# Shared experts ahead of the routing's counts, expert weights behind x, a token table built by two engines

## The chip, the core and the metric

The kernel runs on one core of a Trainium2 chip: TensorE (PE; PEld are its weight loads), VectorE (DVE), ScalarE (ACT), GpSimd (POOL) and SyncE (SP), with their own instruction queues, one SBUF, eight banks of PSUM and sixteen DMA engines. The metric is the device time of one execution in microseconds; the median of three runs counts.

## The reference

One transformer layer with pre-normalization, 4096 tokens (2 x 2048) of 256 numbers, in fp32. The attention half is unchanged here. The second half is a mixture of experts, of which each token takes two of 16, with two shared experts that all tokens take:

```python
x = x + attention(_layernorm(x), Wq, Wk, Wv, Wg, Wo, q_gain, lambda_param)
xf = _layernorm(x).reshape(-1, 256)
weights, idx = gate(xf, gate_w, gate_b)      # softmax over 16; best 2 of 4 groups, then best 2
y = sum over the two experts e of a token: weight * ((silu(xf @ We1[e] + be1[e]) * (xf @ We3[e] + be3[e])) @ We2[e] + be2[e])
z = (silu(xf @ ws1 + bs1) * (xf @ ws3 + bs3)) @ ws2 + bs2      # the shared experts, 2 x 128 wide
out = x + y + z
```

## The kernel before

The kernel is written engine by engine: each stage is a function with a block in which every engine has its own program, and hand-placed semaphores order them. A stage ends with a barrier of all engines. The stages are `project` and `attend` (to about 1192 us of the trace), `finish` (to 1281), `route` (to 1345), `experts` (to 1487) and `combine` (to the end).

W is an SBUF tile of 128 x 18 x 770 fp32 that holds the weights and biases of the 16 experts and, as entries 16 and 17, of the two shared ones. Before its load, `project` and `attend` use its space for other things. The load is one DMA of 6.9 MB that SP issues at the end of `attend` (L495).

`finish` goes over eight blocks of 512 tokens: it transposes the attention's output (L882), multiplies it with w_o (L890), adds it to x (L840), normalizes (L845 to L860), writes the normalized rows to DRAM as `xn_rows` (GpSimd, L773, out of one buffer `f_xn` that VectorE may fill again when the write has landed), transposes them into `XT` (L899, L799) and computes the gate's logits (L908). SP first loads three constants (L761: w_o, the identity, gate_w), for all of which TensorE waits ahead of its first transpose, and then the blocks of x one after the other (L763, L765).

`route` is a chain of small VectorE instructions over all 4096 tokens. The first part (L1044 to L1088) chooses two experts for each token. TensorE then counts the tokens of each expert (L1140) and ranks each token within its expert (L1143, L1147), VectorE reads counts (L1097) and ranks (L1109) and computes a slot for each pair of token and expert; slots are sorted by expert, and each expert is filled up to tiles of 128 slots, 80 tiles in all. The token table (L1118 to L1123 and L1154) turns that around: for each of 64 groups of 128 pairs VectorE writes one row of two parts, a one-hot of the slot's column in its tile (128 wide) and one of its tile times the token's number (80 wide), and TensorE multiplies the two and sums over the groups. The rows lie in a ring of 32 buffers. At last VectorE computes the expert of each tile (L1127 to L1129) and casts the table (L1132).

`experts` gathers the rows of each tile (GpSimd, L1206), puts them through its expert and writes `sorted_y`. `combine` computes the shared experts for the eight blocks: up (L1432), silu on ScalarE (L1378), the gated product on VectorE (L1395), down (L1443), and adds them and a bias to X (L1403, L1407). For each block GpSimd gathers the two routed results of each token, 8 gathers of 128 rows for a block (L1366); VectorE multiplies them by their weights and adds them (L1415), 8 instructions for a block in two groups, and SP writes the block out (L1357). VectorE takes a block in this order: bias, y of the shared experts, the gated products of the next block, then the gathered rows.

## Time and profile before

| | us |
|---|---|
| median of 3 runs (1584.96 to 1587.26) | 1585.23 |
| the profiled execution | 1585.77 |
| its span in the trace | 1583.9 |
| TensorE busy, share | 1244.9, 79% |
| ScalarE busy, share | 1225.3, 77% |
| VectorE busy, share | 609.1, 38% |
| GpSimd busy, share | 180.3, 11% |
| mean granted clock of TensorE, of 1 | 0.937 |

Busy times are sums over stages with different limits; ScalarE's share is nearly all from `attend`. What a change in one stage is worth must be read from that stage's stretch. Times in the trace are microseconds from the start of the span. A granted clock of 1.00 is 2.4 GHz, 0.50 is 1.2 GHz. A busy TensorE is not one at its peak: its weight loads and the lower clock count as busy too.

### The profile page before, as it was taken

What the parts mean: (1) busy time and instruction counts of PE and PEld (TensorE: products, weight loads), DVE (VectorE), ACT (ScalarE), POOL (GpSimd) and SP (SyncE); (2) the same over time, 40 slices, a digit from 0 to 9 for tenths busy, and PEclk for the clock granted to TensorE, in tenths of its full rate; (3) what the DMA queues carried; (4) which work ended last, traced back from release to release, by engine and by line L of the source; (5) the groups of instructions that cost most, each with busy time, mean ns of one, the idle gap of its engine ahead of it and who ended that gap; (6) DMA issues with size and microseconds to landing.
All of it is one profiled execution on the core that took longest, in us unless ns stands there. A gap on an engine that the chain in (4) does not pass through costs nothing. (4 is left out here: it accounts for less than half of the span.)

```text
span 1583.9 us, 27285 instructions
## 1 busy us (share of the span) xinstructions
PE 1244.9 (79%) x9888; PEld 549.7 (35%) x9888; DVE 609.1 (38%) x1580; ACT 1225.3 (77%) x1476; POOL 180.3 (11%) x176
## 2 busy tenths in 40 slices
PE   4555388888888888888888888888884937999997
PEld 2333132222222222232222222222223827888654
DVE  4766273322221211155332222112112679566376
ACT  1433399999999999999999999999992610788411
POOL 3112000000000000000000000000000000555475
PEclk9977599999999999999999999999996955899999
DMA  4454342222232330023142233023007320455544
GB/s 138 136 182 146 127 128 70 65 54 54 57 75 57 67 67 2 27 77 106 59 107 54 54 67 67 19 49 67 1 13 256 106 89 1 142 159 157 113 141 143
DMA packets 78743, 138.65 MB, mean 88 GB/s; under 512 B 19888, under 2 KB 43952, under 8 KB 76464
## 3 DMA queue, kind: packets, MB, share of 16 engines
q1 hardware_dynamic: 65168, 112.91, 24.9%
q0 software_dynamic: 8064, 23.08, 5.5%
q10 hardware_dynamic: 5408, 1.26, 0.4%
q8 instruction: 68, 1.11, 0.3%
q14 instruction: 35, 0.29, 0.1%
HBM read 97.35 MB, written 39.85 MB: 87 GB/s over the span
## 5 line engine op out<-in xcount | busy, mean ns | idle before, releaser
L522 ACT ACTIVATE a_probs<-psum 128x1024 f32<-128x1024 f32 x1088 | 999.2, 1130 | 2.6 <-PE psum L655 2.4
L680 PE MATMUL psum<-a_probs,V 128*32 128x512 f32 (+3 forms) x5120 | 582.0, 540 | 2.9 <-DVE a_probs L564 2.6
L564 DVE TENSOR_TENSOR a_probs<-a_probs,a_cap 128x256 f32<-128x256 f32 x512 | 198.9, 423 | 645.0 <-ACT a_probs L522 643.4
L655 PE MATMUL psum<-q_rows,k_rows 32*128 32x512 f32 (+3 forms) x2560 | 276.8, 447 | 179.7 <-ACT a_probs L522 163.4
L655 PEld LDWEIGHTS psum<-q_rows,k_rows 32*128 32x128 f32 x2560 | 116.7, 184 | 600.1 <-ACT a_probs L522 541.7
L680 PEld LDWEIGHTS psum<-a_probs,V 128*32 128x32 f32 x5120 | 111.8, 108 | 156.5 <-issue 136.3
L773 POOL DMA_DIRECT2D xn_rows<-f_xn x8 | 6.3, 784 | 1111.5 <-DVE f_xn L860 1111.5
L1216 ACT COPY work<-W 128x770 f32 x80 | 66.7, 834 | 81.7 <-DVEq L1244 62.8
L1299 PE MATMUL psum<-e_xsT,work 128*128 128x128 f32 x640 | 89.3, 284 | 0.2 <-issue 0.2
L1206 POOL DMA_INDIRECT work<-xn_rows,token x80 | 75.4, 942 | 119.2 <-POOLq L939 64.9
L1299 PEld LDWEIGHTS psum<-e_xsT,work 128*128 128x128 f32 x640 | 79.3, 195 | 4.5 <-issue 1.8
L1378 ACT ACTIVATE c_act<-psum,W 128x512 f32<-128x512 f32 x16 | 11.0, 687 | 75.4 <-PE psum L1432 75.4
L391 PE MATMUL psum<-W 128*128 128x448 f32 x128 | 63.2, 658 | 7.4 <-DVE V L321 6.3
L1432 PE MATMUL psum<-XT,W 128*128 (+1 forms) x128 | 59.1, 608 | 3.0 <-DVEq L1387 3.0
L402 PE MATMUL psum<-W 128*128 128x128 f32 (+1 forms) x96 | 17.5, 332 | 54.7 <-DVE p_outq L342 50.3
L1264 DVE TENSOR_TENSOR work<-psum,work 128x256 f32<-128x256 f32 x80 | 34.0, 425 | 46.8 <-PE psum L1308 46.8
L1308 PE MATMUL psum<-work,e_hid 128*128 128x256 f32 x160 | 49.9, 394 | 0.8 <-DVE e_hid L1257 0.8
L391 PEld LDWEIGHTS psum<-W 128*128 128x128 f32 x128 | 30.1, 243 | 36.9 <-issue 35.1
L207 POOL TENSOR_TENSOR W<-W 128x640 f32<-128x640 f32 x16 | 26.6, 1687 | 122.7 <-DVE W L317 122.7
L570 DVE COPY a_outT<-psum 128x512 f32<-128x512 f32 x32 | 22.1, 690 | 40.7 <-PE psum L680 40.7
L1287 PE MATMUL psum<-e_ident,work 128*128 128x128 f32 x160 | 31.8, 281 | 7.4 <-DMA work<-xn_rows,token 7.4
L1366 POOL DMA_INDIRECT work<-sorted_y,slot x32 | 33.6, 1049 | 22.7 <-POOLq L1160 13.3
(144 smaller groups left out, 977.5 us busy)
## 6 DMA issues: line engine op xcount, KB each, us to landing
q_parts<-p_outq SPq DMA_DIRECT2D x64, 256.0 KB
q_rows<-q_parts SPq DMA_DIRECT2D x256, 64.0 KB, 2.5
k_rows<-k_parts SPq DMA_DIRECT2D x64, 256.0 KB, 5.0
k_rows<-k_parts SPq DMA_DIRECT2D x64, 192.0 KB, 3.7
sorted_y<-work SPq DMA_DIRECT2D x80, 128.0 KB
k_rows<-k_parts SPq DMA_DIRECT2D x64, 128.0 KB, 2.4
W<-experts SPq DMA_DIRECT2D x1, 6930.0 KB, 21.3
Y<-x SPq DMA_DIRECT2D x8, 512.0 KB, 3.8
```

The costliest lines, as they stand in the source:

```text
L391: last = nc.tensor.matmul(pj[:, t, 0:COLS], xnT[:, c, t * P:(t + 1) * P], wt[:, c, :], start=(c == 0), stop=(c == DC - 1))
L522: nc.scalar.activation(probs[:, u % P_BUFS], psum[:, s * 2:s * 2 + 2, :], ACT.Exp, scale=SCALE).then_inc(exp_rdy, 1)
L564: done = nc.vector.tensor_tensor(square, square, cap[:, None, :].to_broadcast([P, 2, P]), ALU.min)
L655: done = nc.tensor.matmul(out[:, at:at + BLK - lo], k_rows[TILE_ROWS[head], i * P:(i + 1) * P], q_rows[TILE_ROWS[head], lo:BLK], start=(at ...
L680: done = nc.tensor.matmul(psum[head * VC:(head + 1) * VC, ACC + n % 2, lo:BLK], V4[:, b * QT + i, k, V_AT[h]:V_AT[h] + VC], probs[:, u % P ...
L1206: nc.gpsimd.indirect_dma_start(xs[:, t % RING, :], None, xn_rows, bass.IndirectOffsetOnAxis(ap=token[:, t:t + 1], axis=0)).then_inc(x_in[t ...
L1216: nc.scalar.copy(wt[:, r, 0:EW], W[:, bass.ds(e, 1), :])
L1264: nc.vector.tensor_tensor(ys[:, r, :], psum[:, 4 + s, 0:DIM], wt[:, r, EW:EW + DIM], ALU.add).then_inc(ys_rdy, 1)
L1299: last = nc.tensor.matmul(psum[:, 2 + s, m * ET:(m + 1) * ET], wt[:, r, a:a + INTER], xsT[:, s, c, :], start=(m == 0 and c == 0), stop=(c ...
L1308: nc.tensor.matmul(psum[:, 4 + s, 0:DIM], hid[:, s, :], wt[:, r, AT_W2:AT_W2 + DIM], start=True, stop=True).then_inc(y_rdy, 1)
L1366: nc.gpsimd.indirect_dma_start(picked[n][:, t * DIM:(t + 1) * DIM], None, sorted_y, bass.IndirectOffsetOnAxis(ap=slot[:, n, t:t + 1], axis ...
L1432: last = nc.tensor.matmul(psum[:, 2 + 2 * s + m, :], W[:, EXPERTS + s, a:a + INTER], XT[:, c, bass.ds(j * BLK, BLK)], start=(c == 0), stop ...
```

## The change

- The load of W moves from the end of `attend` to SP's program in `finish`, behind the loads of x. Engines that read W wait for it: TensorE and ScalarE in `route`, ScalarE in `experts`.
- The shared experts of the first three blocks (EARLY_BLOCKS) are computed in `route`. TensorE does up and down for them ahead of the counts; ScalarE adds the bias of the third product and takes the silu, GpSimd multiplies the two; ScalarE copies y out of PSUM and GpSimd adds it to X. `combine` does the other five, in loops written out, and its VectorE takes a block in another order: bias, the gated products and y of shared block 3 + j, then the gathered rows of block j.
- The rows of the token table are float32r and lie in a ring of 8. VectorE writes their first part and GpSimd their second.

The core of the diff:

```diff
@@ -491,8 +492,6 @@
             for n in range(2, len(STEPS)):
                 sp.wait_ge(s_rdy, PAIRS * first[n - 1])
                 load_rows(sp, rows, q_parts, k_parts, n, rows_in)
-            sp.wait_ge(s_rdy, PAIRS * UNITS)
-            sp.dma_start(W[:], w["experts"].rearrange("e p n -> p e n")).then_inc(weights_in, 16)
 
         @block.scalar
         def _(act):
...
@@ -763,6 +762,7 @@
                 sp.dma_start(X[:, bass.ds(i * BT, BT), :], x_dram[:, bass.ds(i * BT, BT), :]).then_inc(x_in, 16)
                 sp.wait_ge(x_in, i * 16 + 16)
                 sp.sem_inc(waited, 1)
+            sp.dma_start(W[:], w["experts"].rearrange("e p n -> p e n")).then_inc(weights_in, 16)
 
         @block.gpsimd
...
-        PAIR_BUFS = 32
-        one_hot = [pairs[:, r * PAIR:(r + 1) * PAIR] for r in range(PAIR_BUFS)]
+        PAIR_BUFS = 8
+        one_hot = [sb(f"r_one_hot{r}", [P, PAIR], F32R) for r in range(PAIR_BUFS)]
+        take = carve(pairs[:])
+        act1, hid, ysum = (take([P, 2, BLK]) for _ in range(3))
+        up_banks = psum[:, 3:7, :].rearrange("p (s m) n -> p s m n", m=2)
+        down_bank = psum[:, 7, :].rearrange("p (t d) -> p t d", d=DIM)
+        HALVES = BT * DIM // BLK
...
+            def gated(j):
+                for s in range(SHARED):
+                    pool.wait_ge(act_rdy, j * SHARED + s + 1)
+                    nc.gpsimd.tensor_tensor(hid[:, s, :], hid[:, s, :], act1[:, s, :], ALU.mult).then_inc(hid_rdy, 1)
+
+            def add(j):
+                for half in range(HALVES):
+                    n = j * HALVES + half
+                    rows = X[:, j * BT + half * 2:j * BT + half * 2 + 2, :]
+                    pool.wait_ge(y_sb, n + 1)
+                    nc.gpsimd.tensor_tensor(rows, rows, ysum[:, half, :].rearrange("p (t d) -> p t d", d=DIM),
+                                            ALU.add).then_inc(y_added, 1)
+
+            for j in range(EARLY_BLOCKS):
+                gated(j)
+                add(j)
+            pool.wait_ge(at_rdy, 1)
+            for k in range(TOP * TILES):
+                n, t = k % TOP, k // TOP
+                if k >= PAIR_BUFS:
+                    pool.wait_ge(pair_used, k - PAIR_BUFS + 1)
+                nc.gpsimd.tensor_scalar(one_hot[k % PAIR_BUFS][:, ET:PAIR], tile_start[:], tile_at[:, n, t:t + 1],
+                                        index[:, t:t + 1], ALU.is_equal, ALU.mult).then_inc(start_rdy, 1)
...
+            act.wait_ge(weights_in, 16)
+
+            def through(j):
+                for s in range(SHARED):
+                    act.wait_ge(h_rdy, j * SHARED + s + 1)
+                    if j:
+                        act.wait_ge(y_rdy, j * HALVES)
+                    nc.scalar.activation(hid[:, s, :], up_banks[:, s, 1, :], ACT.Identity,
+                                         bias=W[:, EXPERTS + s, AT_B3:AT_B3 + 1])
+                    nc.scalar.activation(act1[:, s, :], up_banks[:, s, 0, :], ACT.Silu,
+                                         bias=W[:, EXPERTS + s, AT_B1:AT_B1 + 1]).then_inc(act_rdy, 1)
+
+            def keep(j):
+                for half in range(HALVES):
+                    act.wait_ge(y_rdy, j * HALVES + half + 1)
+                    if j:
+                        act.wait_ge(y_added, (j - 1) * HALVES + half + 1)
+                    nc.scalar.copy(ysum[:, half, :], psum[:, 7, :]).then_inc(y_sb, 1)
+
+            for j in range(EARLY_BLOCKS):
+                through(j)
+                keep(j)
...
+            dve.sem_inc(at_rdy, 1)
             for k in range(TOP * TILES):
                 n, t = k % TOP, k // TOP
-                dve.wait_ge(pair_used, k + 1)
-                row = one_hot[k % PAIR_BUFS]
-                nc.vector.tensor_scalar(row[:, 0:ET], column[:], within[:, n, t:t + 1], None, ALU.is_equal)
-                nc.vector.tensor_scalar(row[:, ET:PAIR], tile_start[:], tile_at[:, n, t:t + 1], index[:, t:t + 1],
-                                        ALU.is_equal, ALU.mult).then_inc(pair_rdy, 1)
+                if k >= PAIR_BUFS:
+                    dve.wait_ge(pair_used, k - PAIR_BUFS + 1)
+                nc.vector.tensor_scalar(one_hot[k % PAIR_BUFS][:, 0:ET], column[:], within[:, n, t:t + 1], None,
+                                        ALU.is_equal).then_inc(col_rdy, 1)
 
...
-            dve.wait_ge(pair_used, TOP * TILES + PAIR_BUFS)
+            dve.wait_ge(pair_used, TOP * TILES)
             then(nc.vector.tensor_copy(token[:], tokens))
...
         def _(pe):
+            def up(j):
+                for s in range(SHARED):
+                    if j:
+                        pe.wait_ge(act_rdy, (j - 1) * SHARED + s + 1)
+                    for m in range(2):
+                        for c in range(DC):
+                            a = (m * DC + c) * INTER
+                            last = nc.tensor.matmul(up_banks[:, s, m, :], W[:, EXPERTS + s, a:a + INTER],
+                                                    XT[:, c, j * BLK:(j + 1) * BLK], start=(c == 0), stop=(c == DC - 1))
+                    last.then_inc(h_rdy, 1)
+
+            def down(j):
+                for half in range(HALVES):
+                    n = j * HALVES + half
+                    pe.wait_ge(hid_rdy, (j + 1) * SHARED)
+                    if n:
+                        pe.wait_ge(y_sb, n)
+                    for s in range(SHARED):
+                        for t in range(2):
+                            at = (half * 2 + t) * P
+                            last = nc.tensor.matmul(down_bank[:, t, :], hid[:, s, at:at + P],
+                                                    W[:, EXPERTS + s, AT_W2:AT_W2 + DIM], start=(s == 0 and t == 0),
+                                                    stop=(s == SHARED - 1), skip_group_check=True)
+                    last.then_inc(y_rdy, 1)
+
+            pe.wait_ge(weights_in, 16)
+            up(0)
+            for j in range(EARLY_BLOCKS):
+                if j + 1 < EARLY_BLOCKS:
+                    up(j + 1)
+                down(j)
...
             for k in range(TOP * TILES):
-                pe.wait_ge(pair_rdy, k + 1)
+                pe.wait_ge(col_rdy, k + 1)
+                pe.wait_ge(start_rdy, k + 1)
...
+            act.wait_ge(weights_in, 16)
...
-            for s in range(SHARED):
-                gated(0, s)
+            def shared(j):
+                rows = X[:, (EARLY_BLOCKS + j) * BT:(EARLY_BLOCKS + j + 1) * BT, :]
+                for s in range(SHARED):
+                    gated(j, s)
+                dve.wait_ge(y_rdy, (j + 1) * SHARED + 2)
+                nc.vector.tensor_tensor(rows, rows, y_sum[j % 2], ALU.add).then_inc(y_used, 1)
+
             for j in range(BLOCKS):
                 rows = X[:, j * BT:(j + 1) * BT, :]
+                if j >= EARLY_BLOCKS:
+                    dve.wait_ge(y_used, j - EARLY_BLOCKS + 3)
                 nc.vector.tensor_tensor(rows, rows, bias[:, None, :].to_broadcast([P, BT, DIM]),
                                         ALU.add).then_inc(bias_rdy, 1)
+                if j < LATE_BLOCKS:
+                    shared(j)
                 dve.wait_ge(bias_rdy, j + 1)
-                dve.wait_ge(y_rdy, (j + 1) * SHARED + 2)
-                nc.vector.tensor_tensor(rows, rows, y_sum[j % 2], ALU.add).then_inc(y_used, 1)
-                dve.wait_ge(y_used, j + 3)
-                if j + 1 < BLOCKS:
-                    for s in range(SHARED):
-                        gated(j + 1, s)
                 dve.wait_ge(fetched[j], 16 * BT * TOP)
...
+            for s in range(SHARED):
+                up(s, EARLY_BLOCKS, s)
+            for j in range(LATE_BLOCKS):
                 for s in range(SHARED):
-                    n, j = (BLOCKS - 2 + u) * SHARED + s, BLOCKS - 2 + u
-                    down(n, j, s, u)
-                    if u == 0:
-                        up(n + 2, j + 1, s)
+                    n = j * SHARED + s
+                    down(n, j, s, j % 2)
+                    if j + 1 < LATE_BLOCKS:
+                        up(n + SHARED, EARLY_BLOCKS + j + 1, s)
```

## Rows read from the trace of the kernel before

**Rows 1.** Stretches: start:end, length, busy PE, PEld, DVE, ACT, POOL, clock, DMA share, GB/s.
```profile
1197.00:1207.60 10.60, 0.00 (x0) 0.00 (x0) 0.00 (x0) 0.00 (x0) 0.00 (x0) 0.50 0.98 356
1281.30:1302.50 21.20, 0.00 (x0) 0.00 (x0) 19.32 (x34) 1.91 (x2) 0.20 (x1) 0.50 0.32 116
1314.20:1341.60 27.40, 26.76 (x125) 26.77 (x126) 27.36 (x130) 0.00 (x0) 0.00 (x0) 0.50 0.00 0
1494.00:1570.00 76.00, 76.00 (x234) 44.29 (x233) 47.28 (x77) 10.31 (x16) 58.33 (x59) 1.00 0.47 142
```

**Rows 2.** Chain that ended last: start, length, what.
```profile
1488.92 8.80 PE psum L1432 x16
1497.72 1.73 PE psum L1443 x8
1499.45 3.43 PE psum L1432 x8
```

**Rows 3.** Timeline, start of `finish`: start, length, engine, line, operation [idle before, releaser].
```profile
1192.75 0.97 SPq L761 DMA_DIRECT2D f_wo<-w_o  x1
1192.93 1.04 ACT L782 COPY f_y<-Y 128x1024 f32<-128x1024 f32 x1 [5.75 <-PEq L872]
1207.66 1.94 PE L882 MATMUL psum<-f_ident,f_y 128*128 128x128 f32 x8 [17.02 <-DMA f_gw<-gate_w]
```

**Rows 4.** DMA issues by line: out, in, queue, count, size, us to landing.
```profile
W<-experts SPq DMA_DIRECT2D x1, 6930.0 KB, 21.3
X<-x SPq DMA_DIRECT2D x8, 512.0 KB, 3.9
xn_rows<-f_xn POOLq DMA_DIRECT2D x8, 512.0 KB, 3.4
work<-sorted_y,slot POOLq DMA_INDIRECT x32, 2.7
f_gw<-gate_w SPq DMA_DIRECT2D x1, 16.0 KB, 11.3
r_bias<-gate_b SPq DMA_DIRECT2D x1, 8.0 KB, 2.2
```

**Rows 5.** Timeline, one block of `finish`.
```profile
1238.15 0.75 POOL L773 DMA_DIRECT2D xn_rows<-f_xn  x1 [6.71 <-DVE f_xn L860]
1243.64 1.39 DVE L860 TENSOR_SCALAR f_xn<-X,f_mv,f_rstd 128x256 f32 x4
```

**Rows 6.** Timeline of `route`, from the counts on.
```profile
1302.65 1.00 PE L1140 MATMUL psum<-r_chosen,r_ones 128*128 128x16 bf16 x32 [21.87 <-DVEq L1089]
1309.70 0.69 DVE L1109 SCALAR_TENSOR_TENSOR Y<-r_first,psum 128x512 f32<-128x512 f32 x1 [1.47 <-PE psum L1147]
1314.26 0.29 DVE L1122 TENSOR_SCALAR work<-r_column,r_within 128x128 f32<-128x128 f32 x1
1314.46 0.32 DVE L1123 TENSOR_SCALAR work<-r_tile_start,r_tile_at,r_index 128x80 f32<-128x80 f32 x1
...
1344.89 0.24 DVE L1132 CAST token<-psum 128x80 uint32<-128x80 f32 x1
```

**Rows 7.** Timeline of GpSimd in `project`, 0 to 150.
```profile
7.86 0.53 POOL L202 MEMSET V<- 128x128 f32 x2
31.88 4.42 POOL L207 TENSOR_TENSOR W<-W 128x640 f32<-128x640 f32 x2 [23.49 <-DVE W L317]
48.47 3.17 POOL L207 TENSOR_TENSOR W<-W 128x640 f32<-128x640 f32 x2 [12.17 <-DVE W L317]
```

**Rows 8.** Timeline of `combine`.
```profile
1489.39 0.94 POOL L1366 DMA_INDIRECT work<-sorted_y,slot  x1 [13.26 <-POOLq L1160]
1494.33 0.69 ACT L1378 ACTIVATE c_act<-psum,W 128x512 f32<-128x512 f32 x1 [9.98 <-PE psum L1432]
1571.70 0.98 POOL L1366 DMA_INDIRECT Y<-sorted_y,slot  x1 [0.30 <-issue]
1578.89 1.67 DVE L1415 SCALAR_TENSOR_TENSOR X<-Y,weight,X 128x256 f32<-128x256 f32 x4
```

More of the change, by code:

```diff
@@ L53 @@
 SHARED = 2
+EARLY_BLOCKS = 3
 ALL_EXPERTS = EXPERTS + SHARED
@@ L417, in _, with attend @@
             transpose_f(BLOCKS - 1)
-def attend(nc, w, W, V, Y, psum, q_parts, k_parts, rows, rows_in, consts, const_in, bounded_flag, flag_rdy, weights_in):
+def attend(nc, w, W, V, Y, psum, q_parts, k_parts, rows, rows_in, consts, const_in, bounded_flag, flag_rdy):
     with ExitStack() as ctx:
@@ L717, in _, with finish @@
                 all_units(bounded=True)
-def finish(nc, w, Y, X, XT, xn_rows, logits, psum):
+def finish(nc, w, W, Y, X, XT, xn_rows, logits, weights_in, psum):
     with ExitStack() as ctx:
@@ L928, in _, with route @@
             gate(BLOCKS - 1)
-def route(nc, w, logits, b2, scratch, pairs, weight, slot, tile_expert, token, psum):
+def route(nc, w, W, X, XT, logits, b2, scratch, pairs, weight, slot, tile_expert, token, weights_in, psum):
     with ExitStack() as ctx:
@@ L991, in route @@
         choice_in = sem("r_choice_in")
-        b2_in, pair_rdy, pair_used = (sem("r_" + n) for n in ("b2_in", "pair_rdy", "pair_used"))
+        b2_in, col_rdy, start_rdy, pair_used = (sem("r_" + n) for n in ("b2_in", "col_rdy", "start_rdy", "pair_used"))
+        at_rdy, h_rdy, act_rdy, hid_rdy, y_rdy, y_sb, y_added = (
+            sem("r_" + n) for n in ("at_rdy", "h_rdy", "act_rdy", "hid_rdy", "y_rdy", "y_sb", "y_added"))
         CHOICE, CONSTS = 3, 7
@@ L1155, in _, with experts @@
                                  stop=(k == TOP * TILES - 1)).then_inc(pair_used, 1)
-def experts(nc, w, W, b2, memory, tile_expert, token, xn_rows, sorted_y, psum):
+def experts(nc, w, W, b2, memory, tile_expert, token, xn_rows, sorted_y, weights_in, psum):
     with ExitStack() as ctx:
@@ L1379, in silu @@
                                          bias=W[:, EXPERTS + s, AT_B1:AT_B1 + 1]).then_inc(act_rdy, 1)
-            silu(0)
-            with act.Fori(1, BLOCKS) as j:
+            for j in range(LATE_BLOCKS):
                 silu(j)
@@ L1447, in down @@
                 last.then_inc(y_rdy, 1)
[L1449 to L1457 removed]
+            for s in range(SHARED):
+                up(s, EARLY_BLOCKS, s)
+            for j in range(LATE_BLOCKS):
                 for s in range(SHARED):
[L1459 to L1462 removed]
+                    n = j * SHARED + s
+                    down(n, j, s, j % 2)
+                    if j + 1 < LATE_BLOCKS:
+                        up(n + SHARED, EARLY_BLOCKS + j + 1, s)
 def layer(nc, w, out):
@@ L1494, in layer @@
             project(nc, w, W, x, V, psum, q_parts, k_parts, rows, rows_in, consts, const_src, consts_in, bounded, flag_rdy)
-            attend(nc, w, W, V, Y, psum, q_parts, k_parts, rows, rows_in, consts, consts_in, bounded, flag_rdy,
-                   weights_in)
+            attend(nc, w, W, V, Y, psum, q_parts, k_parts, rows, rows_in, consts, consts_in, bounded, flag_rdy)
         logits = sb("logits", [P, TILES, EXPERTS])
@@ L1499, in layer @@
         XT = sb("XT", [P, DC, TOKENS])
-        finish(nc, w, Y, X, XT, xn_rows, logits, psum)
+        finish(nc, w, W, Y, X, XT, xn_rows, logits, weights_in, psum)
         b2 = flat[:, 0:EXPERTS * DIM].rearrange("p (e d) -> p e d", d=DIM)
@@ L1508, in layer @@
         work = sb("work", [P, TILES * DIM])
-        route(nc, w, logits, b2, scratch, work, weight, slot, tile_expert, token, psum)
-        experts(nc, w, W, b2, work, tile_expert, token, xn_rows, sorted_y, psum)
+        route(nc, w, W, X, XT, logits, b2, scratch, work, weight, slot, tile_expert, token, weights_in, psum)
+        experts(nc, w, W, b2, work, tile_expert, token, xn_rows, sorted_y, weights_in, psum)
         combine(nc, w, W, X, XT, (work, flat), weight, slot, sorted_y, weights_in, psum, out)
```

13 lines of the change are left out of this document (2 added, 11 removed).

## The prediction

> **What bounds the kernel now.** I read the table of stretches first, then the chain of work that ended last, then the timelines of the three stages that the diff touches, and last the DMA list. The attention stage, up to 1190 us, is untouched, and so are the experts between 1346 and 1486; I leave both out of the sum. The table of stretches shows three places where TensorE does nothing or little [rows 1]: 1197 to 1207.6, no engine busy while the DMA engines are at 0.98; 1281.3 to 1302.5, VectorE busy for 19.3 of 21.2 us, TensorE idle; and 1314.2 to 1341.6, VectorE busy for 27.36 of 27.4 us and TensorE for 26.8 at a granted clock of 0.50 (1.2 GHz). From 1494 to 1570 TensorE is busy for every microsecond at 1.00 (2.4 GHz). The chain that ended last is those matmuls of the shared experts, in steps of 3.43 and 1.73 us [rows 2], two of each to a block: 10.32 us, and eight blocks. That looks as if three blocks moved away would save 31 us. The timeline of GpSimd in the same stretch says otherwise: its first gather is issued at 1489.39 and its last, the 64th, at 1571.70 [rows 8], so the gathers take as long as the matmuls.
>
> **Part 1, the weights behind the rows of x.** Now W is issued at 1185 and takes 21.3 us to land [rows 4]; the three constants issued from 1192.75 on stand behind it in the same queue, gate_w lands 11.3 us after its issue, and the first transpose waits for it until 1207.66 [rows 3, 4]. A small load on this queue with nothing ahead lands in 2.2 us [rows 4]. With three issues some 0.7 us apart (an estimate, below the 1 us and more that they take in the jam), the last lands at about 1196.3, and the whole finish stage starts 11.3 us earlier: f_y is copied from 1192.93 on and waits for nothing. The gain is 11.3 us, 9 if the constants land as late as 1198.6.
> What it costs: W now flies from about 1232 (the eight blocks of x go one by one, 3.9 us to land [rows 4] and some 0.8 to the next issue) to 1255, beside three of the writes of xn_rows. Each write goes out of one buffer that VectorE fills again 5.5 us after the write's issue (1238.15 to 1243.64) [rows 5], and lands in 3.4 us [rows 4], so 2.1 us are free. If both streams get half of the engines, the half megabyte lands some 1.3 us later and costs nothing; if W gets three quarters, it lands at 7.3 and costs 1.8 each, about 5 in all. Behind W in its own queue gate_w needed 11.3; taken as the end for a write beside it, that would be 3 x 5.8 = 17 us, but these writes are in another queue. I take 1.0. W lands well before routing starts, so the new waits on weights_in cost nothing. Part 1: -10.3 (-11.3 to -4).
> The Trainium skill (DMA: Bandwidth & Descriptors, Queues, rings and completion order) says that an engine takes turns between queues packet by packet; no row of this case shows two large streams at once. By that rule packets of unlike size could give W the larger share, and the sum would be 4 us higher.
>
> **Part 2, three blocks of shared experts ahead of the counts.** TensorE takes its queue in order, and the diff puts all of up and down for three blocks ahead of the counts and ranks. Now these wait only for VectorE's choice: TensorE is idle for 21 us, starts the counts at 1302.65, and the ranks end near 1309.6, 28.3 us after the start of the stage at 1281.3; VectorE waits for them 1.47 us [rows 6]. The new chain, in us from the start of the stage T, with matmul steps of 3.43 and 1.73, an ACT pass over 512 columns at 0.69 [rows 2, 8], and a GpSimd pass over 512 at about 1.3 (two of 640 take 3.17 [rows 7]):
> up(0) is sixteen steps from a cold clock as in the combine stage now, 8.8 [rows 2]: T+8.9. up(1) 6.9: T+15.8. ACT and GpSimd have made hid(0) by T+11.6. down(0) is two halves of 1.75 in one bank, with a copy of 0.69 and its handovers between them: T+20.3. ACT reads block 1 only after its second copy (its waits on y_rdy), two passes, T+22.3: TensorE waits 2.2. up(2): T+29.2. down(1): T+33.7. ACT copies, makes block 2 by T+36.9, GpSimd multiplies after its add, T+38.4: TensorE waits 4.9. down(2) ends at T+42.8 at full clock. Behind the gap of 5 us ahead of the table the clock now reads 0.50 [rows 1], and behind the idle 3.0 us at 1488.9 the first sixteen steps of the combine stage take 8.80 in place of 6.9 [rows 2]; with half clock behind the 4.9 us gap it is T+46.2. Counts and ranks then take 7.0 us as now (1302.65 to 1309.6, mostly at 0.50), or an estimated 4.3 at full clock (halving the part at 0.50). The ranks are ready at T+47.1 to T+53.2; I take T+50.5, since the second gap is sure and the rows show 1.2 GHz behind a longer and a shorter one. VectorE's own 19.3 us [rows 1] lie inside that time, and any delay of it by GpSimd is hidden. Part 2 costs 22.2 us (18.8 to 24.9). This step carries the forecast: 21 us of idle time are used, but 42 to 46 are put into them.
>
> **Part 3, the token table.** Now VectorE needs 27.3 us for 64 pairs (1314.26 to 1341.6), 0.43 each, then 3.3 for owner and tile_expert and a cast at 1344.89 [rows 6]: 30.9 to the end. TensorE is nearly as slow, two weight loads of 0.22 for each row. After it, VectorE writes only the column (0.2 of the 0.43: its two instructions begin at 1314.26 and 1314.46), TensorE does one float32r matmul for two fp32 passes, at most half its time, and GpSimd writes 80 elements with two operations. That price is in no row. From below: half of the 0.53 that two memsets of 128 elements take [rows 7], or less with VectorE's 0.2 as the end; from above: 0.6, if such a pass is held up as the first pair of GpSimd was (4.42 in place of 3.17 [rows 7]). In proportion to the 640-element pass, 80 elements cost 0.2, and the memset leaves some 0.2 for what does not grow with the size; I take 0.38. With eight buffers VectorE can be eight rows ahead, so the end is 56 rows at GpSimd's pace, 8 columns at 0.2, 3.3 for the owners and 0.3: 21.3 + 1.6 + 3.6 = 26.5. Part 3: -4.4; at 0.2 it is -14.5, at 0.6 it is +8.
> The Trainium skill (Advanced Engine Details and Errata, VectorE Performance Modes) speaks against the split: the second SBUF port of VectorE is shared with GpSimd, and the two block one another. The pair of 4.42 agrees with it as far as it goes; by that rule in full the sum is rival (b).
>
> **Part 4, the combine stage with five blocks.** 64 gathers remain, 1.31 us from one to the next; the last lands 2.7 to 2.8 after 1571.70 [rows 4, 8], at 1574.5, then eight multiply-adds in two groups, 3.4 us: 1577.9, where the last pair of groups now ends at 1580.56 [rows 8]. So at most 2.6 are saved. The order of VectorE changes too: now it gates block j+1 before the adds of block j, afterwards it does so behind them. From the add of y, one round is 1.2 + 3.4 (adds) + 1.2 (bias) + 0.7 (gate) + 1.7 + 3.4 + 1.7 (TensorE) + 0.3 = 13.7, and TensorE has a gap of 3.3 in each. First add of y at 1504.7 as now (1488.92 + 8.80 + 1.73 + 3.43 + 1.73 and a handover [rows 2]), fifth (no up before it) at 1556; then block 4 and three rounds of 4.6: bias of block 7 done at 1571, 3 us ahead of the gathers. If the clock drops in each of the four gaps, at some 2 to 2.7 us a time, the end moves from 1577.9 to 1580 to 1584. Part 4: -0.5 (-2.6 to +4).
>
> **Sum.** -10.3 + 22.2 - 4.4 - 0.5 = +7.0. The profiled execution took 1585.8 (span 1583.9, 1.9 around it), 0.5 above the median of the three runs; so 1592.8 as a profile, 1592 against the median.
>
> **Rivals.** (a) Faster: GpSimd's row hides behind VectorE's column, so that VectorE's 0.2 paces the table: 12.8 + 3.6 = 16.4, -14.5, and with W's flight free the sum is -11.3 + 22.2 - 14.5 - 0.5 = -4.1: 1581. It decides from a row of about 0.25 us down, where the sum crosses zero. For it: 80 elements are few, a memset of 128 took 0.27. Against: two operations, two per-partition scalars and a semaphore for each row. (b) GpSimd and VectorE hold each other up in the table, so that a row costs 0.38 + 0.2 = 0.58: 56 x 0.58 + 5.2 = 37.7, +6.8, sum +18.2: 1603. For it: the pair of 4.42; against: VectorE uses its port for only part of each row. This is the rule of the skill named under part 3. (c) No change: the clock stays at 1.00 through the gaps of the routing stage and the combine stage: -10.3 + 18.8 - 4.4 - 2.6 = +1.5: 1586.7. Against it: both gaps named in part 2. (d) The change saves what it moves, 31 us, less what the ranks lose: ruled out as far as the gathers go, under 0.03.
>
> **How the numbers follow.** Forecast (+4 to +14) 0.43, (a) 0.20, (b) 0.14, (c) 0.20, (d) 0.03. Faster by over 0.2% (3.2 us, about what can be told from no change): (a) and (d) nearly whole, 0.22. Within: (c) nearly whole, 0.19. Slower: 0.59. The range reaches to (a)'s lower part, with a table at VectorE's pace and a clock that stays up partly, 1579, and just past (b), 1605. The likeliest's own range is 1589 to 1599.
>
> **What would show it.** Right: the first transpose of the finish stage some 11 us earlier; VectorE waiting some 20 us for TensorE ahead of the copy of the counts (now none); the count matmuls starting some 43 to 47 us after the stage begins; a token table paced by GpSimd at 0.3 to 0.45 a row; a chain at the end that goes through the gathers, not TensorE. Wrong: GpSimd's rows under 0.25 us, down(2) done before T+40, the writes of xn_rows held up by W for more than 5 us in all, or a combine stage that ends more than 3 us earlier after its start than now.

## The result, and the profile after

The changed kernel takes 1615.21 us (median; 1614.49 to 1616.22) beside 1585.72 for the kernel before, run with it: ratio 1.0185, interval 1.0168 to 1.0203. It is 29.5 us slower. The forecast was 1592.0 with a range of 1579 to 1605: the direction was right, the size was not, and the range did not hold it. The profiled execution has a span of 1613.0 us, 29.1 above that of before.

Where the 29.1 us come from is read off five marks in the two traces. Each row is the length of a stretch; the forecast is that of the prediction's parts.

| stretch, by its marks | before | after | difference | forecast |
|---|---|---|---|---|
| start to the memset that opens `route` | 1281.33 | 1273.11 | -8.2 | -10.3 |
| from there to the table's first row | 32.9 | 56.1 | +23.2 | +22.2 |
| table to the first gather of `experts` | 32.1 | 45.1 | +13.0 | -4.4 |
| `experts`, to the first gather of `combine` | 143.0 | 142.0 | -1.0 | 0 |
| first gather of `combine` to the end | 94.5 | 96.6 | +2.1 | -0.5 |

So the table is the miss: 17.4 of the 22 us between forecast and result. A single trace is good to a microsecond or two here: attention, which no kernel of this document changes, ends between 1190.8 and 1193.7 in the eleven traces (read at the issue of f_wo), and the `experts` row lies between 141.8 and 144.6, so its -1.0 says nothing.

The timeline of the kernel after, from the start of `finish` to the end of the token table (columns: start, length, engine, line, operation, idle before and what ended it):

```profile
1195.46 1.94 PE L882 MATMUL psum<-f_ident,f_y 128*128 128x128 f32 x8 [5.75 <-DMA f_gw<-gate_w]
...
1273.15 17.02 PE L1195 MATMUL psum<-XT,W 128*128 128x512 f32 x32 [0.59 <-PEq L721]
...
1296.47 7.13 PE L1195 MATMUL psum<-XT,W 128*128 128x512 f32 x16 [1.84 <-ACT work L1069]
...
1312.53 2.94 PE L1208 MATMUL psum<-W,work 128*128 128x256 f32 x8 [4.46 <-POOL work L1035]
1316.23 3.75 PE L1208 MATMUL psum<-W,work 128*128 128x256 f32 x8 [0.77 <-ACT work L1077]
...
1320.94 0.17 DVE L1149 COPY r_count<-psum 128x16 f32<-128x16 f32 x1 [21.21 <-PE psum L1223]
1324.54 0.69 DVE L1161 SCALAR_TENSOR_TENSOR Y<-r_first,psum 128x512 f32<-128x512 f32 x1 [0.20 <-PE psum L1230]
...
1329.23 42.96 POOL L1053 TENSOR_SCALAR r_one_hot<-r_tile_start,r_tile_at,r_index 128x80 fp32r<-128x80 f32 x64 [7.28 <-DVEq L1170]
...
1372.85 0.24 DVE L1184 CAST token<-psum 128x80 uint32<-128x80 f32 x1 [2.92 <-PE psum L1238]
```

The first row answers to the transpose of [rows 3]: 12.2 us earlier. The next four belong to TensorE's early blocks; the copy of the counts, which waited for nothing before, now waits 21.21 us behind them, and the ranks (L1161) come at 1324.54 in place of 1309.70 [rows 6]. The last two are the table: 64 rows of GpSimd in 42.96 us, 0.67 a row, where VectorE needed 27.4 for the whole [rows 1].

The waits between 1190 and 1375 (engine, what it waited on, the releaser: total, times, longest) name the same three places:

```profile
DVE r_count L1149 <- PE psum L1223: 21.2, 1, 21.2
...
PE psum L1238 <- POOL r_one_hot L1053: 16.2, 61, 1.6
...
DVE f_xn L860 <- DMA xn_rows<-f_xn: 4.6, 2, 2.5
```

The second says who paces the table: TensorE waited for GpSimd in 61 of 64 rows. The third is new, and belongs to `finish`: VectorE stood twice before a buffer whose write had not landed.

The table of stretches (columns as in [rows 1]) and the shares of the chain that ended last, from the page:

```profile
1273.10:1294.00 20.90, 20.09 (x46) 9.86 (x47) 19.24 (x32) 6.42 (x8) 4.37 (x4) 0.85 0.31 118
1294.00:1320.90 26.90, 18.99 (x84) 11.66 (x85) 5.43 (x6) 7.58 (x13) 11.65 (x10) 0.87 0.00 1
1329.20:1372.30 43.10, 25.52 (x63) 18.08 (x63) 21.43 (x67) 0.00 (x0) 42.96 (x64) 0.50 0.00 1
```

```profile
POOL 4%; issue 1%; DVE 0%; DMA 0%; POOLq 0%; DVEq 0%
```

The first stretch is what the change wanted: TensorE busy beside VectorE's choice, where it was idle [rows 1]. The second is what it paid: 26.9 us in which VectorE does 5.4 us of work. In the third only GpSimd is busy all the time. And the end of the kernel no longer goes through TensorE's matmuls [rows 2] but through GpSimd's gathers: three of eight blocks are gone from TensorE, and the stage is not a microsecond shorter.

### The profile page after: what moved, and what is told of

It is laid out like the page before. It is cut to its first block and busy times, and to the rows that moved or that the text cites. A ratio compares the mean times of both kernels' runs of the same rounds, so it can differ in the third digit from the quotient of the medians.

```text
span 1613.0 us, 27174 instructions
## 1 busy us (share of the span) xinstructions
PE 1253.1 (78%) x9823; PEld 543.2 (34%) x9824; DVE 594.9 (37%) x1507; ACT 1232.4 (76%) x1488; POOL 245.1 (15%) x252
## 5 line engine op out<-in xcount | busy, mean ns | idle before, releaser
L1464 ACT ACTIVATE c_act<-psum,W 128x512 f32<-128x512 f32 x10 | 6.9, 687 | 60.8 <-PE psum L1520 60.8
L1053 POOL TENSOR_SCALAR r_one_hot<-r_tile_start,r_tile_at,r_index 128x80 fp32r<-128x80 f32 x64 | 43.0, 683 | 7.3 <-DVEq L1170 7.3
L1238 PE MATMUL psum<-r_one_hot 128*128 128x80 f32 x64 | 25.9, 405 | 22.4 <-POOL r_one_hot L1053 16.2
L1520 PE MATMUL psum<-XT,W 128*128 128x512 f32 x80 | 38.7, 632 | 3.0 <-DVEq L1472 3.0
## 6 DMA issues: line engine op xcount, KB each, us to landing
W<-experts SPq DMA_DIRECT2D x1, 6930.0 KB, 22.6
```

The costliest lines, as they stand in the source:

```text
L1053: nc.gpsimd.tensor_scalar(one_hot[k % PAIR_BUFS][:, ET:PAIR], tile_start[:], tile_at[:, n, t:t + 1], index[:, t:t + 1], ALU.is_equal, ALU. ...
L1520: last = nc.tensor.matmul(psum[:, 2 + 2 * s + m, :], W[:, EXPERTS + s, a:a + INTER], XT[:, c, j * BLK:(j + 1) * BLK], start=(c == 0), stop ...
```

## The experiments

Each kernel is the changed one with an edit, or the one before with a part of the change; ratios are to runs of the kernel before made beside it.

**VectorE builds the whole table again (e1_vector_table).** The changed kernel, ring and float32r kept:

```diff
@@ gpsimd
-            for k in range(TOP * TILES):
...
-                nc.gpsimd.tensor_scalar(one_hot[k % PAIR_BUFS][:, ET:PAIR], tile_start[:], tile_at[:, n, t:t + 1],
-                                        index[:, t:t + 1], ALU.is_equal, ALU.mult).then_inc(start_rdy, 1)
@@ vector
+                nc.vector.tensor_scalar(row[:, ET:PAIR], tile_start[:], tile_at[:, n, t:t + 1], index[:, t:t + 1],
+                                        ALU.is_equal, ALU.mult).then_inc(col_rdy, 1)
```

> The changed kernel with one thing undone: VectorE writes both parts of each row of the token table, GpSimd none; the float32r rows, the ring of 8, the early shared experts and the place of the weights stay. If GpSimd's row (0.67 us each in the changed kernel) paces the table: a row costs VectorE 0.43 again, the table and its tail 31 us in place of 43.7, and the kernel takes 1602 to 1604. If it is the short ring of 8 or the handover to TensorE with one float32r matmul that paces it: the rows stay at 0.6 or more and the kernel stays within 3 us of 1615.

Measured 1605.09 us, ratio 1.0114 (1.0095 to 1.0132), 1 us above the 1602 to 1604 of the first theory. From the last cast before the table (1330.65) to the cast behind it (1361.77) are 31.1 us, as before (1313.77 to 1344.89); in the changed kernel they are 44.2. The split of the table costs 10 us by the medians and 13 by these casts, where -4.4 was forecast; float32r and the ring of 8, which stay in this run, change the table's time by nothing. The wait for the counts (21.3 us) and the slow last stage stay, so they are not the table's.

**No early blocks (e2_no_early).** The changed kernel with the split table and W behind x, but all eight blocks in `combine` as before:

```diff
...
-            for j in range(EARLY_BLOCKS):
-                if j + 1 < EARLY_BLOCKS:
-                    up(j + 1)
-                down(j)
...
```

> The changed kernel without the early shared experts: all eight blocks in the combine stage as before the change, the weights behind x and the shared table stay. If the place of the three blocks ahead of the counts costs what the trace says: the wait of VectorE ahead of the copy of the counts (21.2 us) is gone, routing is 23 us shorter, and the combine stage is some 2 us shorter, since its gathers are held up less: 1589 to 1592. If the early blocks were worth something in the combine stage, as the count of blocks says, it loses up to 31 us there and the kernel stays at 1610 or more.

Measured 1590.3 us, ratio 1.0032 (1.0022 to 1.0042). The counts are copied 24.1 us after the stage begins, as before (24.2), the gathers of the last stage run 82.2 us from first to last, as before (82.3), and the chain that ends last goes through TensorE's matmuls again:

```profile
by line: PE psum L1447 3.6%; PE psum L1458 1.5%; DVE X L1430 0.4%; DVE X L1422 0.1%; DVE X L1418 0.1%; DVE c_hid L1410 0.0%; ACT c_act L1393 0.0%; issue 0.0%; DVEq L1346 0.0%; DVEq L1402 0.0%
```

**The weights alone (e3_weights_only).** The kernel before with one edit, W's load at the end of `finish`'s queue (and, not shown, ScalarE's wait for it in `experts`):

```diff
@@ attend
-            sp.wait_ge(s_rdy, PAIRS * UNITS)
-            sp.dma_start(W[:], w["experts"].rearrange("e p n -> p e n")).then_inc(weights_in, 16)
@@ finish
                 sp.sem_inc(waited, 1)
+            sp.dma_start(W[:], w["experts"].rearrange("e p n -> p e n")).then_inc(weights_in, 16)
```

> The kernel before with the first part of the change alone: the weights loaded behind the rows of x. If the load ahead of the constants cost 11 to 12 us and its new place costs the writes of the normalized rows 4 us (two waits of VectorE for such a write, 2.5 and 2.1 us, in the changed kernel): 1585.5 - 8 = 1577 to 1579. If those two waits came from the early blocks or the code around: 1573 to 1574.

Measured 1579.96 us, ratio 0.9955 (0.9938 to 0.9971): faster than before, 1 us above the theory's 1577 to 1579. The profiled execution is the slowest of the four (1583.16; the others 1576.61 to 1580.39). In it the first transpose starts at 1196.98, 10.7 us earlier, but `route` only 3.0 us earlier (1278.31). The waits show a part of the 7.7 us lost between:

```profile
DVE f_xn L859 <- DMA xn_rows<-f_xn: 3.6, 2, 2.6
```

They leave TensorE idle for 2.35 us (0.39 and 1.96 ahead of its transposes of f_xn). The rest is its clock: the products with w_o (L889) take 5.41 us in the block at 1229.98 and 6.42 in the one at 1258.79, 3.72 in the others, and the transposes of f_y behind the second wait 1.78 in place of 1.04. Here is one such stretch (columns as in [rows 1]), and under it the same stretch of the changed kernel, which has the waits and not the slow clock:

```profile
1255.00:1260.00 5.00, 5.00 (x23) 4.82 (x22) 2.03 (x11) 2.08 (x4) 0.00 (x0) 0.50 0.30 102
```

```profile
1255.00:1260.00 5.00, 5.00 (x31) 4.54 (x31) 2.24 (x11) 1.33 (x3) 0.75 (x1) 1.00 0.15 49
```

The slow block at 1229.98 need not be W's doing: e6_weights_in_route has one as well (5.41 us from 1238.71 on), with no W in flight.

The three runs give the price of W once and of the other parts twice. W: 0.9955, -7.1 us. The split table: 1615.2 - 1605.1 = +10.1 with early blocks and 1590.3 - 1580.0 = +10.3 without. The early blocks: 1605.1 - 1580.0 = +25.1 with VectorE's table and 1615.2 - 1590.3 = +24.9 with the split one. That they add up, -7 + 10 + 25 = +28, follows from how the differences are taken; what the runs show is that neither price depends on the other part.

**GpSimd's part with VectorE idle (e4_columns_first).** No early blocks; VectorE builds all 64 columns first, then GpSimd its 64 parts alone:

```diff
+        cols = take([P, TOP * TILES, ET])
...
-            dve.sem_inc(at_rdy, 1)
...
+                nc.vector.tensor_scalar(cols[:, k, :], column[:], within[:, n, t:t + 1], None,
+                                        ALU.is_equal).then_inc(col_rdy, 1)
...
+            dve.sem_inc(at_rdy, 1)
             dve.wait_ge(pair_used, TOP * TILES)
```

> No early blocks, and the table taken apart: VectorE writes all 64 columns and the owners first, and only then does GpSimd write its 64 rows, with VectorE idle; both parts are fp32, so TensorE needs some 0.43 us a row. If GpSimd's 0.67 us a row is its own price: its rows stay at 0.62 to 0.67 each. If it is VectorE's use of the port that they share that holds it up: 0.3 to 0.45 each. Its time is no matter; it is longer by the 16 us that no longer overlap.

Measured 1605.59 us (a single run; span 1603.9). GpSimd's timeline:

```profile
1325.61 39.33 POOL L1037 TENSOR_SCALAR r_one_hot<-r_tile_start,r_tile_at,r_index 128x80 f32<-128x80 f32 x64 [48.84 <-DVEq L1141]
```

39.33 us for 64 are 0.61 each, with no VectorE instruction beside them; with it they were 0.67. So nine tenths of the price are GpSimd's own, and contention, on which the rival (b) rested, is worth 0.06 in the mean. (These parts are fp32, those of the changed kernel float32r. That isn't the difference: the last rows of the changed kernel, built when VectorE has finished, come 0.61 us apart too, by TensorE's matmuls at 1371.11, 1371.72 and 1372.34.) Of the 3.6 us that the 0.06 make over 64 rows, 1.3 fell on a single one: TensorE waited 1.57 us for it, against 0.25 otherwise, while VectorE's comparison for the owners, with two operands in SBUF, ran from 1366.66 to 1368.14.

**The part in two halves (e5_two_halves).** The kernel of the last run, with each part built by two instructions of 40 elements:

```diff
+                H = E_TILES // 2
-                nc.gpsimd.tensor_scalar(one_hot[k % PAIR_BUFS][:, ET:PAIR], tile_start[:], tile_at[:, n, t:t + 1],
+                nc.gpsimd.tensor_scalar(one_hot[k % PAIR_BUFS][:, ET:ET + H], tile_start[:, 0:H], tile_at[:, n, t:t + 1],
+                                        index[:, t:t + 1], ALU.is_equal, ALU.mult)
+                nc.gpsimd.tensor_scalar(one_hot[k % PAIR_BUFS][:, ET + H:PAIR], tile_start[:, H:E_TILES],
+                                        tile_at[:, n, t:t + 1],
```

> The run e4_columns_first with each of GpSimd's 64 parts of 128x80 built by two instructions of 128x40 instead of one; GpSimd still works with VectorE idle. It settles what the 0.61 us of a part (640 ns in the row) is made of. Theory A, the price goes by the elements: the two halves together take 0.6 to 0.7 us, the table stage stays as it was and the span stays at 1604 to 1610. Theory B, most of it is a fixed price of the instruction: a half takes about as long as the whole, 0.5 to 0.6 us, the 64 parts take 64 x 1.1 = 70 us instead of 39, and the span rises by some 31 us to about 1635.

Measured 1624.35 us (a single run; span 1622.2): neither theory. The halves follow one another every 0.475 us:

```profile
1321.80 0.49 POOL L1040 TENSOR_SCALAR r_one_hot<-r_tile_start,r_tile_at,r_index 128x40 f32<-128x40 f32 x1
1322.27 0.49 POOL L1038 TENSOR_SCALAR r_one_hot<-r_tile_start,r_tile_at,r_index 128x40 f32<-128x40 f32 x1
```

From 0.475 for 40 elements and 0.615 for 80 a straight line gives 0.0035 us for an element and 0.335 for the instruction whatever its size. Two points make a line but don't test it. By that line somewhat over half of a part's 0.61 us is there before the first element.

**The weights in `route` (e6_weights_in_route).** The kernel before with W's load behind the constants of `route`:

```diff
@@ route
+            sp.dma_start(W[:], w["experts"].rearrange("e p n -> p e n")).then_inc(weights_in, 16)
             sp.wait_ge(b2_in, 16)
```

> The kernel before, with W's one transfer of 6.9 MB issued by SyncE in the routing stage, behind that stage's constants, instead of ahead of the rows of x (part 1 of the change) or behind them. In the run e3_weights_only the load behind x brought the first transpose forward by 10.7 us, but two waits for the writes of the normalized rows came up beside W's flight (3.6 us), and 5.8 us were left of the gain. Theory: those writes were held up by W's packets; with W issued after them the waits go back to nothing, and the whole 10.7 to 12 us are left: 1573.5 to 1575.5. Rival: the waits were not W's, or W's flight now delays the routing stage's own constants or the fetch of what comes next: 1579 to 1582, as in e3_weights_only.

Measured 1574.84 us, ratio 0.992 (0.9904 to 0.9937), 5 us better than behind x. No wait for a write of xn_rows is left, and the DMA rows (out, in, queue, size, us to landing) show the same writes without W beside them, in this run, and with it, in e3_weights_only:

```profile
W<-experts SPq DMA_DIRECT2D x1, 6930.0 KB, 27.9
...
xn_rows<-f_xn POOLq DMA_DIRECT2D x8, 512.0 KB, 3.4
```

```profile
W<-experts SPq DMA_DIRECT2D x1, 6930.0 KB, 23.2
...
xn_rows<-f_xn POOLq DMA_DIRECT2D x8, 512.0 KB, 4.3
```

The medians hide the size of it: of the eight writes of e3_weights_only, the two with W beside them all the way landed in 8.0 and 7.5 us (issued at 1233.73 and 1243.91), and the last three, without it, in 3.4. `route` opens at 1272.28, 9.1 us earlier than before, and W lands in a stage that has no large transfer of its own but b2.

**Every second part by GpSimd (e7_half_rows).** The kernel of e6_weights_in_route, with the table in float32r through a ring of 8:

```diff
@@ gpsimd
+            for k in range(1, TOP * TILES, 2):
...
+                nc.gpsimd.tensor_scalar(one_hot[k % PAIR_BUFS][:, ET:PAIR], tile_start[:], tile_at[:, n, t:t + 1],
+                                        index[:, t:t + 1], ALU.is_equal, ALU.mult).then_inc(start_rdy, 1)
@@ vector
+                if k % 2 == 0:
+                    last = nc.vector.tensor_scalar(row[:, ET:PAIR], tile_start[:], tile_at[:, n, t:t + 1],
+                                                   index[:, t:t + 1], ALU.is_equal, ALU.mult)
```

> e6_weights_in_route, with the table built in float32r through a ring of 8, and with GpSimd building every second of the 64 second parts instead of all; VectorE builds the others and all first parts. If the price of one GpSimd part (0.67 us) is all that was wrong with the split: two rows cost VectorE 2 x 0.20 + 0.23 = 0.63 us and GpSimd 0.67 us, so the table takes 32 x 0.67 = 21.5 us instead of 27.3, and the time is 5 to 6 us under that of e6_weights_in_route, about 1568 to 1569. Rival 1: TensorE, which shows 26 to 27 us of matmul time in this stage at half clock, is already next to the bound, and the stage stays at 26 to 27 us: within 1 us of e6_weights_in_route. Rival 2: both engines slow each other in turn (GpSimd's part above 0.8 us): slower than e6_weights_in_route.

Measured 1567.93 us, ratio 0.9878 (0.9861 to 0.9894): faster than both kernels, by some 19 and 47 us. The stretch of the table:

```profile
1303.70:1326.70 23.00, 19.66 (x63) 15.90 (x63) 22.92 (x98) 0.00 (x0) 22.94 (x32) 0.50 0.00 1
```

VectorE and GpSimd are both busy for all of its 23.0 us (27.3 by VectorE alone), GpSimd at 0.72 a part; float32r and the ring alone had changed nothing (e1_vector_table). The idea of the split was sound; its proportion was not.

**One early block (e8_one_block).** The first experiment's kernel with one block ahead of the counts, and VectorE's order in `combine` as before:

```diff
-EARLY_BLOCKS = 3
+EARLY_BLOCKS = 1
...
-                if j < LATE_BLOCKS:
-                    shared(j)
...
+                    if n + 1 < LATE_BLOCKS:
+                        for s in range(SHARED):
+                            gated(n + 1, s)
...
```

> e1_vector_table (the changed kernel with both table parts built by VectorE) with one early block of the shared experts instead of three, and with VectorE's work of the last stage in the order of the kernel before (the gate of the next block ahead of the multiply-adds). It tells whether early blocks as such are the loss, or only those that don't fit ahead of the counts. Theory: VectorE is busy choosing experts until 21 us behind the start of the routing stage (T); one block needs 8.9 us of products, some 4.5 us of gate, and 7.5 us of products, so it ends at about T+21, the counts are copied at T+24 to T+26 instead of T+47.8, and the 22 us come back. The last stage is then set by the gathers (82 to 83 us from first to last, 10 us behind the last), which gives back 2 us at most against the kernel without early blocks: 1577 to 1581. Rival: any product of the shared experts ahead of the counts delays them (ScalarE's and GpSimd's steps slowed beside VectorE, counts at T+30 or later), and the last stage is no shorter: 1586 or more.

Measured 1582.71 us, ratio 0.9977 (0.9963 to 0.9991), just above the theory's 1577 to 1581. TensorE in `route`:

```profile
1275.41 9.96 PE L1189 MATMUL psum<-XT,W 128*128 128x512 f32 x16 [0.59 <-PEq L721]
1288.37 3.48 PE L1202 MATMUL psum<-W,work 128*128 128x256 f32 x8 [2.99 <-POOL work L1035]
1292.62 1.97 PE L1202 MATMUL psum<-W,work 128*128 128x256 f32 x8 [0.77 <-ACT work L1070]
1298.21 1.00 PE L1217 MATMUL psum<-r_chosen,r_ones 128*128 128x16 bf16 x32 [3.63 <-DVEq L1134]
```

One block ends 19.2 us after the stage begins (1275.37), and TensorE then waits 3.63 us for VectorE's choice: it fits, and 22 of the 24 us by which the counts came later are gone (they are copied 25.7 us after the stage begins, with three blocks at 47.8, before at 24.2; four VectorE steps beside GpSimd's took 0.2 to 0.9 us longer, and GpSimd's product of 512 columns 1.32 and 1.56). But it brings nothing either (0.9977 beside 0.9955 in e3_weights_only, intervals overlapping): the gathers need 86.1 us from first to last, and the end lies on them. With 82.3 us the time would be 1578.9, an estimate, some 1 us under that without early blocks (1579.96).

**No bias (e9_no_bias).** The changed kernel without the eight adds of bs2 in `combine`; it leaves that part of the output out:

```diff
-                nc.vector.tensor_tensor(rows, rows, bias[:, None, :].to_broadcast([P, BT, DIM]),
-                                        ALU.add).then_inc(bias_rdy, 1)
+                dve.sem_inc(bias_rdy, 1)
```

> The changed kernel without the eight adds of the output bias bs2 to X in the last stage: it leaves out that part of the computation. In the changed kernel's trace each gather of the last stage that starts within such an add lasts 1.6 to 2.0 us instead of 0.95, and ends 0.81 us after the add's end. Theory: the add holds GpSimd's issue up, which makes the first-to-last time of the 64 gathers 87.0 us; without it every gather takes 0.95 and 0.30 to the next, 63 x 1.25 = 78.8 us, and the time falls by about 7 us to 1607 to 1609. Rival: other VectorE work beside the gathers (the multiply-adds of picked rows, which read two SBUF operands as well) holds them up as much, or the long gathers come from something else: 1613 to 1616.

Measured 1608.1 us, ratio 1.0133 (1.011 to 1.0155), as the theory had it. First what the timeline of the changed kernel shows, an add of the bias and the gathers before and with it:

```profile
1564.57 0.95 POOL L1452 DMA_INDIRECT work<-sorted_y,slot  x1 [0.30 <-issue]
1565.80 1.22 DVE L1495 TENSOR_TENSOR X<-X,c_bias 128x1024 f32<-128x1024 f32 x1
1565.82 2.01 POOL L1452 DMA_INDIRECT Y<-sorted_y,slot  x1 [0.30 <-issue]
```

The add ends at 1567.02, the gather 0.81 later; five such gathers took 2.01 or 2.02, and three that began later within an add 1.6 to 1.8. All eight ended 0.81 or 0.82 behind their add. Without the adds the 64 gathers take 79.96 us from first to last (87.03 in the changed kernel), and the two groups have a mean of 0.97 in place of 1.07 (columns: count, busy, mean ns, idle before):

```profile
L1452 POOL DMA_INDIRECT work<-sorted_y,slot x32 | 30.9, 966 | 22.6 <-POOLq L1244 13.2 <-issue 9.4
L1452 POOL DMA_INDIRECT Y<-sorted_y,slot x32 | 30.8, 963 | 9.7 <-issue 9.7
```

The multiply-adds of gathered rows, which read two operands in SBUF as well, are still there in this run; gathers beside them took 0.94 to 1.22, so that rival is worth a little at most.

The kernel before has the same eight adds. Its first two hold a gather up as much (1.80 and 2.02 us). Then VectorE comes to them 0.8 us before a gather's issue, in five blocks running (1523.07 and 1523.88 for one), because its rounds are locked to TensorE's 10.32 us: the issue meets only the end of the add and takes 1.23. In the changed kernel the rounds are others (13.6 us from add to add in two of them), and the two start together five times. VectorE's order is not the reason by itself: e8_one_block has the order of the kernel before and gathers of 1.6 to 2.0 us beside seven of its adds. There each round of VectorE waits for the gathered rows (3.58 us in one), where in the kernel before it waits for TensorE and ScalarE (1.06 and 2.07 us). That the meeting point follows from what paces VectorE's round is argued from these rows, not tested.

## Why the prediction was right or wrong

**Part 1, -10.3 forecast, -8.2 measured.** The gain was right: the first transpose is 12.2 us earlier (11.3 of them the queue, 0.9 an earlier end of attention, by f_wo's issue at 1191.81, which is scatter between traces). The cost of W's flight was put at 1.0 and is 4.0 in this trace (waits of 4.6 us for two writes). The step that failed is "I take 1.0", from both streams getting half of the engines. While the changed kernel's write issued at 1233.63 flew (queue and kind: packets, MB, share of the engines' time from 1234 to 1241; the first is W's queue, the second the write's), W moved 2.28 of 2.80 MB:

```profile
q1 hardware_dynamic: 740, 2.28, 84.6%
q0 software_dynamic: 143, 0.52, 18.3%
```

That write landed in 7.8 us, and two of e3_weights_only in 8.0 and 7.5: the prediction's other case, three quarters to W and 7.3, with some 5 us as its cost, was the right one. W itself landed in 22.6 us, beside 21.3 with nothing large next to it [rows 4], so it gave up little and the writes paid. The end of 5 us held here. In the eight traces with W behind x the waits for writes run from 3.4 to 5.4 us and the whole loss between transpose and `route` from 3.7 to 7.7; the three above 5 (e2_no_early, e3_weights_only, e4_columns_first) are those where TensorE also ran slow in two blocks. The Trainium skill (DMA: Bandwidth & Descriptors, Queues, rings and completion order) has engines take turns between queues packet by packet, from which the prediction drew that packets of unlike size might give W the larger share. W did take it, but the profile's packets are nearly alike, 3.1 and 3.6 KB in the mean of the rows above, so the reason for it stays open.

**Part 2, +22.2 forecast, +23.2 measured.** Each link can be laid beside the chain of the prediction, from T = 1273.1. up(0) and up(1) end at T+17.1 (15.8), up(2) at T+30.5 (29.2), down(1) at T+35.0 (33.7), TensorE's two waits are 1.84 and 4.46 us (2.2 and 4.9), down(2) runs mostly at half clock behind the second (2.94 and 3.75 us where the others take 1.89 and 1.96; granted clock 0.56 from 1312.5 to 1320.0) and ends at T+46.9 (46.2), and the ranks are taken at T+51.4 (50.5). The clock choice between the ends, full or half, was decided rightly from the two gaps in [rows 1, 2]; this also ended rival (c), which needed 1.00 in this stage and in `combine`. One early block instead of three gave 22 of 24 us back, which shows the cause: not the early work, but what of it stands ahead of the counts in TensorE's order when VectorE is done.

**Part 3, -4.4 forecast, +13.0 measured.** This is the step that failed, by its size. The pace was rightly given to GpSimd, but at 0.38 us a row; it is 0.67, above the upper end of 0.6 as well. The price came from instructions of another kind [rows 7]: a memset, which reads nothing, and a product of 640 elements scaled down by size. Neither contains what a small instruction of this kind costs to begin with: by the line through e4_columns_first and e5_two_halves that is 0.34 us, where the prediction left some 0.2. Which of its features costs that (two operations, two per-partition scalars, or none of them) no run separates. At 0.67 the part's own formula gives 56 x 0.67 + 1.6 + 3.6 = 42.7, +11.8, close to what was measured, though not by the path that it describes: the end lies on all 64 rows of GpSimd (42.96 us) and the cast, and VectorE's last columns and owners, done by 1369.93, run beside them. With the upper end in place of 0.38 the sum would have been +19.4, 1604.6, still 10 us short. Rival (a) needed rows of 0.25 us. Rival (b) came nearest in time (1603) but for a reason that is wrong: contention adds 0.06 us, not 0.2. Wrong without effect was "at most half its time" for TensorE's float32r matmuls: they are 64 in place of 128, but TensorE was busy for 25.5 us in the table, beside 26.8 before.

**Part 4, -0.5 forecast, +2.1 measured.** That the gathers bound the stage was right, and so was VectorE's round: the adds of y stand at 1547.80, 1561.35 and 1574.92, 13.6 us apart (13.7). The 2.6 us behind the last gather were saved (from its issue to the end 12.2 us before, 9.6 after), but the forecast kept the gathers at 82.3 us. They took 87.0, and the last run shows why: the adds of the bias hold their issue up, and in the changed rounds of VectorE more of them meet the start of a gather. The step that failed is that the new rounds were only costed on VectorE, not on the gathers beside it. The fall of the clock that widened this part's range to +4 did not come: 0.97 from 1523 to 1575. Rival (d), 31 us saved, is out by the chain's end.

**The whole.** With 12.2 and 4.0 for W, 0.67 for the row, 87.0 for the gathers and the 2.6 us saved behind them, the same sum gives (-12.2 + 4.0) + 22.2 + 11.8 + (4.7 - 2.6) = +27.9, of 29.1 measured. The structure was nearly complete; three prices were too low, all three of something that two engines or two queues share or that GpSimd does, and all erred to the same side. The direction came out right because part 2 is large, not because the table was understood: the forecast had it gain. The range took each part at its own ends, but its upper end, 1605, was drawn just past (b) instead of at the sum of the parts' upper ends (-4 + 24.9 + 8 + 4 = +33).

## What to carry to other kernels

Work moved into an engine's idle time costs nothing only as far as it fits before what that engine does next: one block of three fitted into the 21 us, and the other two put the counts back by 22 us. A part of a small instruction's price doesn't shrink with its size, so take an engine's price from the nearest instruction of the same kind, and if there is none, widen the range and divide the work by the measured price (GpSimd with half of the parts gained 6.9 us, with all of them it lost 10). Before counting on an idle queue or a gather's pace, ask what the move puts beside it: W beside the writes of xn_rows cost waits of 3.4 to 5.4 us in eight traces, the bias beside the gathers 4.7 us more than before, and issuing W one stage later took the first away.

## What the runs showed of the hardware

A gather that GpSimd began while VectorE ran a 128x1024 add with both operands in SBUF did not finish its issue before the add did: up to 2.02 us in place of 0.95, with 0.81 or 0.82 behind the add's end, at all eight adds of the changed kernel. A gather begun before the add was not held up (1522.63 in the kernel before, 0.95 us, the add from 1523.07 on). The add of y, with one operand in PSUM, held nothing up: it ran from 1574.92 to 1576.14, and the gather begun at 1575.63 took 0.95. The Trainium skill (SBUF — State Buffer, SBUF: two separate sides) has VectorE and GpSimd share a pair of ports as a lock, which a VectorE instruction with two SBUF inputs holds against a GpSimd instruction that reads SBUF; the trace agrees, if the gather's reading of its slots is what waits, which no row shows.

A GpSimd tensor_scalar with two operations and two per-partition scalars took 0.475 us for 128x40, 0.61 for 128x80, 0.67 to 0.72 in the mean with VectorE at work beside it; VectorE's own took 0.23 (0.43 for the row less 0.20 for the column).

A load of 6.9 MB and writes of 0.5 MB on another queue did not share the DMA engines evenly: from 1234 to 1241 the load moved 2.28 of 2.80 MB, and the write landed in 7.8 us in place of 3.4.
